# One bias product over 33 partitions, and low parts and gate products regrouped on GpSimd, in the feed-forward of a two-block kernel

### What is the reference?

```python
h = _layernorm(x, axis=-1) * (1 + cb) + sb
x = x + gb * _L0_ffn_ref(h, ...)

def _L0_ffn_ref(x, ...):
    amp = jax.nn.sigmoid(x @ amp_w + amp_b)
    ph = jnp.tanh(x @ ph_w + ph_b) * math.pi
    h = (jnp.cos(ph) + jnp.sin(ph)) * amp
    for l in range(L):                                  # L = 2
        e = h @ ent_w[l] + ent_b[l]
        ent = e @ ent_pw[l] + ent_pb[l]
        h = _layer_norm(h + ent, ln3_g[l], ln3_b[l])
        t = jnp.einsum('bsd,pdf->pbsf', h, path_w[l]) + path_b[l][:, None, None, :]
        mod = jnp.cos(phase[l]) + jnp.sin(phase[l])
        interf = jnp.sum(t * mod[:, None, None, :], axis=0)
        h = _layer_norm(h + interf, ln4_g[l], ln4_b[l])
    return h
```

### What does the change do?

The bias row's two parts are laid into partitions 0 and 32 of one tile, with a matching `pick` tile whose rows 0 and 32 are one and the rest zero, so one product over 33 partitions replaces two over one partition. The bias arithmetic runs on 33 equal partitions instead of one. GpSimd makes the low part of both halves of a unit, ahead of the reciprocal deviation; VectorE makes none. The gate products are two wide instructions, placed behind the first two reciprocal deviations of the layer norm, and the additions of the offset to x follow batch by batch.

```diff
         def _(g):
-            ln1.gpsimd(g, 0)
-            ln1.gpsimd(g, 1)
+            for row in (0, BROWS - 1):
+                g.memset(pick[row:row + 1, :], 1.0).then_inc(s_pick, 1)
+            g.wait_ge(s_pick, 2)
+            ln1.inverse(g, 0)
             g.wait_ge(s_gate2, 16)
             g.wait_ge(s_rows2, 32)
-            for b in range(B):
-                g.tensor_tensor(gg[:, b, :], gate[:, b * D:(b + 1) * D], g4, ALU.mult).then_inc(s_gg, 1)
-            g.wait_ge(s_gg, B)
-            for b in range(B):
-                gb_ = gate[:, b * D:(b + 1) * D]
-                g.tensor_tensor(gb_, gb_, b4, ALU.mult).then_inc(s_gg, 1)
-            g.wait_ge(s_gg, 2 * B)
-            g.wait_ge(ln1.xn, NT)
-            with g.Fori(0, B) as b:
+            gates = gate[:].rearrange("p (b d) -> p b d", b=B)
+            g.tensor_tensor(gg[:], gates, g4.unsqueeze(1).broadcast_to([P, B, D]), ALU.mult).then_inc(s_gg, 1)
+            g.wait_ge(s_gg, 1)
+            g.tensor_tensor(gates, gates, b4.unsqueeze(1).broadcast_to([P, B, D]), ALU.mult).then_inc(s_gg, 1)
+            ln1.split_lo(g, 0)
+            ln1.inverse(g, 1)
+            g.wait_ge(s_gg, 2)
+
+            def add_bias(b):
+                g.wait_ge(ln1.xn, TB * b + TB)
                 for t in range(TB):
                     xt = x[:, b * TB + t, :]
-                    g.tensor_tensor(xt, xt, gate[:, ds(b * D, D)], ALU.add).then_inc(s_xb, 1)
+                    g.tensor_tensor(xt, xt, gate[:, b * D:(b + 1) * D], ALU.add).then_inc(s_xb, 1)
+            add_bias(0)
+            ln1.split_lo(g, 1)
+            for b in range(1, B):
+                add_bias(b)
...
             def body(j, s):
                 b = j % B
-                g.wait_ge(s_hhi, KT * (B + j) + 1)
-                g.tensor_tensor(hT_lo[:, 0, ds(b * S, S)], hq[s][:, 0, :], hT_hi[:, 0, ds(b * S, S)],
-                                ALU.subtract).then_inc(s_hlo, 1)
+                for c in range(KT):
+                    g.wait_ge(s_hhi, KT * (B + j) + c + 1)
+                    g.tensor_tensor(hT_lo[:, c, ds(b * S, S)], hq[s][:, c, :], hT_hi[:, c, ds(b * S, S)],
+                                    ALU.subtract).then_inc((s_hlo, s_hlo1)[c], 1)
                 inverse(j + 2, (s + 2) % NSL)
...
-                    for br in (brow_hi, brow_lo):
-                        terms.append((ones16[:, :], br[:, ds(st, 1), :].rearrange("p a d -> p (a d)")))
+                    terms.append((pick[:, :], brow[:, ds(st, 1), :].rearrange("p a d -> p (a d)")))
...
-                v.tensor_scalar(brow_hi[:, st, :], wrow[:], WS, None, ALU.mult).then_inc(s_brow, 1)
+                v.tensor_scalar(brow[:, st, :], wrow[:], WS, None, ALU.mult).then_inc(s_brow, 1)
...
-                v.scalar_tensor_tensor(brow_lo[:, st, :], wrow[:], WS, brow_hi[:, st, :], ALU.mult, ALU.subtract
+                low = slice(BROWS - 1, BROWS)
+                v.scalar_tensor_tensor(brow[low, st, :], wrow[low, :], WS, brow[low, st, :], ALU.mult, ALU.subtract
                                        ).then_inc(s_brow, 1)
...
                 statistics(j + 2, (s + 2) % NSL, modulate)
-                b = j % B
-                v.wait_ge(s_hhi, KT * (B + j) + 2)
-                v.tensor_tensor(hT_lo[:, 1, ds(b * S, S)], hq[s][:, 1, :], hT_hi[:, 1, ds(b * S, S)],
-                                ALU.subtract).then_inc(s_hlo1, 1)
 
             def last():
-                v.wait_ge(s_gg, B)
+                v.wait_ge(s_gg, 1)
```

More of the change, by code:

```diff
@@ L67 @@
 PTW = 3 * TSTEP + 2 * TB * P
+BROWS = 33
 class Kit:
@@ L134, in build @@
     ident = new("ident", [P, P], F32)
-    ones16 = new("ones16", [1, P], F16)
+    pick = new("pick", [BROWS, P], F16)
     mhalf = new("mhalf", [P, NT], F32)
@@ L405, in _ @@
                 g.memset(entry[:, i:i + 1], float(i)).then_inc(s_const, 1)
-            g.memset(ones16[:], 1.0).then_inc(s_const, 1)
+            g.memset(pick[:], 0.0).then_inc(s_const, 1)
             g.memset(mhalf[:], -0.5).then_inc(s_const, 1)
@@ L977, in build @@
     path = b2a("path", [P, LE, PWN, KT, D], F32)
-    brows = b2a("brows", [1, 6, D], F32)
+    brows = b2a("brows", [BROWS, 6, D], F32)
     wst = b2a("wst", [P, KT, D], F32)
@@ L986, in build @@
     wst_lo = b2("wst_lo", [P, 4, KT, D], F16)
-    wrow = b2("wrow", [1, D], F32)
-    brow_hi = b2("brow_hi", [1, 4, D], F16)
-    brow_lo = b2("brow_lo", [1, 4, D], F16)
+    wrow = b2("wrow", [BROWS, D], F32)
+    brow = b2("brow", [BROWS, 4, D], F16)
     NSL = 3
@@ L1019, in build @@
     ln1 = LayerNorm("ln1", xnq[0:2], hq[0:2], bank[6:8], 0, CB, SB)
-    s_path, s_gate2 = (k.sem(n) for n in ("path_in", "gate2_in"))
+    s_path, s_gate2, s_pick = (k.sem(n) for n in ("path_in", "gate2_in", "pick_rows"))
     (s_ahi, s_alo, s_ph, s_mod2, s_wp, s_whi2, s_wlo2, s_wmm, s_brow, s_wready, s_z, s_act2) = (
@@ L1098, in _ @@
         def _(sp):
-            sp.dma_start(brows[:].rearrange("p r d -> p (r d)"), A["rows"][:, R_ENTPB * D:R_PHASE * D]
+            sp.dma_start(brows[:].rearrange("p r d -> p (r d)"),
+                         bass.AP(tensor=A["rows"].tensor, offset=R_ENTPB * D, ap=[[0, BROWS], [1, 6 * D]])
                          ).then_inc(s_path, 16)
@@ L1293, in ent_product @@
                 for kc in range(EC):
-                    ins = pe.matmul(bank[5][0:1, 0:D], cols[:, C_ENTB + l * EC + kc:C_ENTB + l * EC + kc + 1],
+                    ins = pe.matmul(bank[5][0:BROWS, 0:D],
+                                    cols[:, C_ENTB + l * EC + kc:C_ENTB + l * EC + kc + 1].broadcast_to([P, BROWS]),
                                     entpw[l][:, kc, :], start=(kc == 0), stop=(kc == EC - 1))
@@ L1333, in first @@
             def first():
+                pe.wait_ge(s_pick, 2)
                 pe.wait_ge(s_wready, 2 * LE - 1)
@@ L1421, in _ @@
                                                ).then_inc(s_mod2, 1)
-                    pb = brows[0:1, LE + l * PWN + p_, :]
-                    v.scalar_tensor_tensor(pb, turnm[0:1, l * PWN + p_, :], SQRT2, pb, ALU.mult, ALU.mult
+                    pb = brows[:, LE + l * PWN + p_, :]
+                    v.scalar_tensor_tensor(pb, turnm[0:BROWS, l * PWN + p_, :], SQRT2, pb, ALU.mult, ALU.mult
                                            ).then_inc(s_mod2, 1)
@@ L1433, in stage_weight @@
                     v.tensor_tensor(wst[:], path[:, l, 0, :, :], path[:, l, 1, :, :], ALU.add).then_inc(s_mod2, 1)
-                    v.tensor_tensor(wrow[:], brows[0:1, LE + 2 * l, :], brows[0:1, LE + 2 * l + 1, :], ALU.add
+                    v.tensor_tensor(wrow[:], brows[:, LE + 2 * l, :], brows[:, LE + 2 * l + 1, :], ALU.add
                                     ).then_inc(s_brow, 1)
@@ L1441, in stage_weight @@
                     n += 2
-                    v.tensor_tensor(wrow[:], bank[5][0:1, 0:D], brows[0:1, l, :], ALU.add
+                    v.tensor_tensor(wrow[:], bank[5][0:BROWS, 0:D], brows[:, l, :], ALU.add
                                     ).then_inc(s_brow, 1)
                 v.wait_ge(s_brow, 3 * i + 1)
-                v.tensor_scalar(brow_hi[:, st, :], wrow[:], WS, None, ALU.mult).then_inc(s_brow, 1)
+                v.tensor_scalar(brow[:, st, :], wrow[:], WS, None, ALU.mult).then_inc(s_brow, 1)
                 v.wait_ge(s_mod2, n)
```

### What did one profiled run look like?

One profiled execution on the slowest core, in us unless ns is written; L12 is line 12 of the kernel. 1 busy time (PEld: TensorE's weight loads), 2 busy tenths in 40 slices (PEclk: granted clock), 3 DMA queues, 4 the chain that ended last, 5 costly groups with the idle time before them and its releaser, 6 DMA issues. The chain is left out here.

```text
span 1066.5 us, 21896 instructions
## 1 busy us (share of the span) xinstructions
PE 944.1 (89%) x5601; PEld 549.7 (52%) x5601; DVE 805.3 (76%) x1849; ACT 587.0 (55%) x1326; POOL 705.7 (66%) x812
## 2 busy tenths in 40 slices
PE   4678999988999988999889885878996788969998
PEld 4444555645555645555555443444663444544555
DVE  5866788888888888888888883988788964575222
ACT  3357677766777766777666661344455344324221
POOL 3637888888888888888888883596354523455221
PEclk9789999999999999999999996988899798989999
DMA  8634443343343432443336543201000000000001
GB/s 307 226 138 69 73 80 77 76 75 66 69 80 76 79 69 54 83 81 76 70 60 139 108 79 70 94 0 65 1 0 0 1 1 1 0 1 20 21 20 39
DMA packets 178624, 70.51 MB, mean 66 GB/s; under 512 B 173169, under 2 KB 173457, under 8 KB 177298
## 3 DMA queue, kind: packets, MB, share of 16 engines
q1 hardware_dynamic: 178578, 69.96, 28.5%
HBM read 25.87 MB, written 2.11 MB: 26 GB/s over the span
## 5 line engine op out<-in xcount | busy, mean ns | idle before, releaser
L732 POOL TENSOR_TENSOR parts<-prob,parts 128x512 f16<-128x512 f32 (+3 forms) x256 | 241.7, 963 | 15.8 <-ACT parts L789 9.4
L726 POOL TENSOR_SCALAR prob<-prob,sinv 128x512 f32<-128x512 f32 (+3 forms) x256 | 155.9, 609 | 68.4 <-DVE sinv L887 50.2
L796 ACT ACTIVATE prob<-prob,smin 128x512 f32<-128x512 f32 (+3 forms) x256 | 140.6, 550 | 85.1 <-DVE smin L878 85.1
L789 ACT ACTIVATE parts<-prob 128x512 f16<-128x512 f32 (+3 forms) x256 | 120.4, 470 | 77.2 <-POOL prob L726 75.2
L878 DVE CUSTOM_DVE_ANT_0 prob<-bank,alibi 128x512 f32<-128x512 f32 (+3 forms) x256 | 113.7, 483 | 8.3 <-PE bank L97 5.8
L964 PE MATMUL bank<-turned,v_hi 128*128 128x128 f16 (+3 forms) x512 | 103.7, 303 | 8.9 <-DMA turned<-parts 8.9
L97 PE MATMUL bank<-hT_hi,wqk_hi 128*128 (+1 forms) x256 | 98.1, 383 | 9.5 <-DVE smin L878 7.9
L825 DVE SCALAR_TENSOR_TENSOR q_lo<-bank,bcol,q_hi 128x512 f16<-128x512 f32 x64 | 48.1, 751 | 73.2 <-ACT q_hi L767 73.2
L97 PE MATMUL bank<-hT_lo,wqk_hi 128*128 (+1 forms) x256 | 97.8, 382 | 0.0
L97 PE MATMUL bank<-hT_hi,wqk_lo 128*128 (+1 forms) x256 | 97.8, 382 | 0.0
L97 PE MATMUL bank<-k_hi,q_hi 128*128 128x512 f16 (+3 forms) x256 | 76.2, 310 | 15.9 <-DVE k_lo L830 7.8
(11 more groups left out here) (245 smaller groups left out, 2522.0 us busy)
## 6 DMA issues: line engine op xcount, KB each, us to landing
stage<-in_wqk SPq DMA_DIRECT2D x4, 1024.0 KB, 7.4
turned<-parts SPq DMA_TRANSPOSE x256, 2.8
idx<-in_idx SPq DMA_DIRECT2D x1, 2144.0 KB, 7.8
x<-in_x SPq DMA_DIRECT2D x1, 2048.0 KB, 8.9
stage<-in_wv SPq DMA_DIRECT2D x2, 1024.0 KB, 12.9
stage<-in_wo SPq DMA_DIRECT2D x2, 1024.0 KB, 11.6
gate<-gate_rows SPq DMA_DIRECT2D x4, 512.0 KB, 4.8
entwT<-in_entwT SPq DMA_DIRECT2D x2, 1024.0 KB, 6.9
```

What stands on the lines that cost most here:

```text
L726: g.tensor_scalar(part, part, sinv[:, t:t + 1], PS, ALU.mult, ALU.mult).then_inc(s_norm, 1)
L732: g.tensor_tensor(prob_part(1, t), prob[:, SOFF[t]:SOFF[t] + (t + 1) * P], prob_part(0, t), ALU.subtract).then_inc(s_plo0, 1)
L789: act.activation(prob_part(0, t), prob[:, SOFF[t]:SOFF[t] + (t + 1) * P], ACT.Copy).then_inc(s_phi0, 1)
L796: act.activation(part, part, ACT.Exp, bias=smin[:, t:t + 1], scale=-1.0, accum_out=ssum[:, t:t + 1]).then_inc(s_exp, 1)
```

### What were the times without the change?

| quantity | value |
|---|---|
| median of 3 runs | 1069.11 us (1067.54 to 1073.01) |
| profiled execution, its own time | 1068.34 us |
| span of the profiled execution | 1066.5 us |
| PE busy in the span | 944.1 us (89%) |
| DVE busy | 805.3 us (76%) |
| POOL busy | 705.7 us (66%) |
| ACT busy | 587.0 us (55%) |
| the feed-forward touched by the change | about 661 to 825 us |
| PE busy, granted clock, 780 to 800 us | 20.00 of 20.00 us, 1.00 |
| PE busy, granted clock, 740 to 760 us | 19.92 of 20.00 us, 0.64 |

### What was predicted before the run?

The prediction took a ring between ScalarE and GpSimd, not TensorE, to set the stage loop's period. Its terms, +6.3 - 1.5 - 3 + 1 - 1.5, gave about +1.3 us, near 1070 us, range 1062 to 1078 us.

### What happened to the run time?

The kernel now needs 0.61% more time.

The changed kernel takes 1072.64 us (median of 20 runs, 1069.01 to 1079.0); the kernel before takes 1067.62 us (median of 20 runs, 1060.91 to 1073.22). The ratio is 1.0061, with a 95% interval of 1.0043 to 1.0079: slower by 0.6%, about 6.5 us by this ratio, where the two medians differ by 5.0 us. The prediction named 1070 us, a range of 1062 to 1078 us, and "no real change" as the likeliest case.

The account below looks back on a forecast made before the run.

Parts of the forecast that it names:

- no real change: Whole kernel: about +1.3 us, near 1070 us; chance of same 0.5, faster 0.2, slower 0.3.
- The ring and not TensorE sets the period: Steady stage loop: TensorE looks full, but a ring between ScalarE and GpSimd sets the period of 5.56 us.
- The size of the ring's growth: Steady stage loop: period grows by 1.16 - 0.45, about 0.7 us, to 6.3 us; nine periods cost about 6.3 us.
- The loop's first units: Start of the stage loop: the saved bias product helps while TensorE is slow; at most 2.2 us, counted as 1.5.
- Ahead of the loop the step: Before the stage loop: GpSimd's additions end some 13 us sooner; 3 us gained, 1 us lost to contention.
- the contention in the layer norm: Layer norm ahead of the loop: contention moved there may cost 1 us.
- VectorE's sine chain: Ahead of the loop: VectorE's sine chain loses its competitor for about 3.8 us; counted as 3 us gained.
- Behind the loop the step: After the stage loop: VectorE's earlier start gives back 1.5 us.
- The forecast sum of +1.3 us: Whole kernel: +6.3 - 1.5 - 3 + 1 - 1.5, about +1.3 us.
- twice the 3 us gained for the sine chain: Faster case: gains ahead of the loop twice the count, near 1063 us; chance of faster 0.2.

### Why was the prediction right, and where it missed?

The main cause of the slowdown is GpSimd's second low part ahead of rstd, in a ring that sets the period of the stage loop: high part on ScalarE, low part and rstd on GpSimd, normalise on ScalarE, and the next high part behind it. The changed kernel took 0.61% longer than before (0.43 to 0.79%). With that low part alone put back on VectorE it took 1067.02 us, 0.13% over before (-0.13 to 0.40%), and the period fell from 6.24 to 5.59 us; with it left on GpSimd but behind rstd it took 1062.94 us, and the period was 5.26 us.

- **The ring and not TensorE sets the period.** The forecast read this from a loop in which TensorE was busy all 20.00 of 20.00 us. It held: with one bias product fewer per tile and nothing else changed, TensorE was busy 17.56 of 20 us and the period stayed at 5.58 us.
- **The size of the ring's growth.** The forecast had 0.7 us more per period, the second low part less what rstd gains without VectorE's subtraction, and 6.3 us in nine periods. Measured were 1.00 us for rstd, a period of 6.24 us, and 56.2 against 50.5 us in nine, 5.7 us more. The 1.01 us that it read for an rstd alone came from a row (763.49) beside which a subtraction of VectorE did run; that one began 0.09 us after rstd, while in the steady loop before it was already running when rstd began, and rstd then took 1.46 us. The size was right all the same.
- **The loop's first units.** The forecast counted 1.5 us less, for the saved bias product while TensorE is slow; the profile shows 14.0 against 15.9 us from the first to the third high part, 1.9 us less. The agreement may be luck: TensorE's mean granted clock in this stretch was 0.70 before and 0.89 after, which the forecast didn't have, and what is due to the product alone isn't shown.
- **Ahead of the loop the step failed: the contention in the layer norm was counted too small.** The forecast counted 3 us gained for VectorE's sine chain and 1 us lost to contention in the layer norm, so 2 us gained. The loop started 2.8 us later (85.4 against 82.6 us). The gate products were taken to fill idle time of GpSimd, but VectorE ran phase instructions in that same time, and two of them grew by 2.03 us each (0.69 to 2.72 and 1.23 to 3.26 us). Of the 4.1 us, 1.7 had been waiting time for TensorE; the rest went to the start of the first modulation, 14.9 instead of 12.6 us behind the feed-forward's first instruction. VectorE's second normalise, beside the first additions into x, grew from 2.84 to 4.33 us. So the second modulation started 28.0 instead of 24.0 us behind the first instruction, and at 24.8 us with gate products and additions put back: the contention cost 3 to 4 us and not 1. The sine chain gained 1.7 us and not 3 (18.8 against 20.5 us from its first instruction on VectorE to the next weight). With gate products and additions put back, the loop started 83.9 us behind the first instruction; in the three kernels with this work moved it started at 84.3 to 85.4. So moving the gate work brought no gain at the loop's start. The bias change, made alone, moved the loop's start from 82.6 to 83.8 us, where the forecast had no term at all; a slower granted clock at the start of the feed-forward (0.78 against 0.85) has a part in that.
- **Behind the loop the step failed in sign.** The forecast gave back 1.5 us for an earlier start of VectorE; from the loop's last high part to the next layer norm it took 0.8 us more (12.5 against 11.7 us). The last pair of low parts took 3.71 us in place of 2.27, beside VectorE's multiplication and addition for x; the multiplication had waited 1.77 us for the normalise at the end of the ring.
- **The sum.** In the two profiles the feed-forward grew by 2.8 - 1.9 + 5.7 + 0.8 = 7.4 us, and the rest of the kernel behind it shrank by 3.5 us, which the forecast didn't have. The forecast sum of +1.3 us was too low, by 4.8 us ahead of the loop and by 2.3 us behind it, and too high by 1.0 us in the loop. That 1072.64 us still lies inside the range of 1062 to 1078 us is in part luck, since the 3.5 us went the other way; the slowdown itself, 0.43 to 0.79%, is small but clear of zero, where the forecast spoke of no real change. One price was also added up wrongly: twice the 3 us gained for the sine chain makes 1067 us and not 1063.

The Trainium skill (SBUF — State Buffer, "Who interferes with whom") states that a VectorE instruction contends with GpSimd for a shared pair of ports when it is in a two-port mode, or has two SBUF inputs while the GpSimd instruction reads SBUF, and that for a two-port mode whoever issues first has the pair for the whole instruction and blocks the other. The trace agrees for the phase instructions: the first of them started at 673.95 us beside a gate product that had begun at 672.98 us, and ended at 676.67 us, 0.55 us behind that product's end, where without the product it takes 0.69 us. It does not agree for every pair: before the change a VectorE subtraction with two SBUF inputs, from 763.58 us, took 0.69 us and ended at 764.27 us, though an rstd on GpSimd had begun at 763.49 us and ended only at 764.50 us.

What stays open: how the bias change makes VectorE's low parts of the weight longer (0.67 to 1.10 us), by how much the moved gate products change the time (1.6 us by ratios whose intervals overlap; the move was not made alone), and whether the 3.5 us behind the feed-forward come from the change.

### What carries over to other kernels?

An engine that is busy all the time need not set the period: follow one unit around from an instruction to its next instance, through the program order of each engine, and add up the links. Work added inside that ring can lengthen the period even on an engine that is half idle: here 1.11 us of GpSimd ahead of the reciprocal deviation cost 0.98 us per period against the same work behind it (6.24 against 5.26 us). So when work has to go onto such an engine, put it behind the instruction that the ring waits for; here that exchange alone was worth 9.4 us. Idle time of GpSimd was not free where VectorE was running long instructions on the path: two gate products lengthened two of them by 2.03 us each.

### What did the runs show of the hardware that was not expected?

TensorE's granted clock behind the loop differed between kernels whose instructions there are the same. Windows of the kernel before and then of the kernel after, 40 to 60 us behind the first statistics of the next layer norm:

```profile
862.96:882.96 20.00, 17.95 (x100) 9.85 (x97) 9.81 (x16) 9.03 (x16) 2.77 (x4) 0.91 0.00 0
```

```profile
874.28:894.28 20.00, 16.13 (x98) 9.32 (x96) 10.83 (x19) 10.22 (x18) 2.77 (x4) 1.00 0.00 0
```

VectorE, ScalarE and GpSimd are as busy from the next norm to the end in both (130.2, 84.1 and 95.4 us). A mean of 0.91 means that TensorE spent part of the stretch at 1.2 and the rest at 2.4 GHz; at 1.00 it was at 2.4 GHz throughout. The two other kernels with both low parts on GpSimd show 1.00 there too, the two with one on VectorE 0.92 and 0.91. TensorE's busy share in the loop does not order them: it was 18.75 of 20 us with rstd put first (1.00 afterwards) and 17.56 with the bias product alone (0.91 afterwards). It goes with 3.5 us less from the next norm to the end after the change (240.0 against 243.5 us), so in these two profiles part of the loop's loss came back there. Each is one profiled execution, and the cause was not tried. Executions of one kernel differ in this too: the mean granted clock of a whole execution was 0.935 to 0.952 in 35 of the kernel before and 0.939 to 0.954 in 20 of the changed one.
